# The second unit of a recommendation tower's first layer, laid out in on-chip memory like the first

## Chip, cores and metric

The kernel runs on the 8 cores of one Trainium2 chip. Each core works on 64 of the 512 batch rows and nothing is exchanged between cores. The metric is the device time in microseconds of the slowest core. Engines are called TensorE (PE in the rows), VectorE (DVE), ScalarE (ACT), GpSimd (POOL) and SyncE (SP, whose queue issues the direct DMAs).

## The reference

For each batch row, 39 embedding rows of 16 floats are looked up, one in each of 39 tables. They form x0 (batch x 39 x 16). Two "CIN" layers follow, each a bilinear form over pairs of fields:

```python
out = jnp.einsum('bhd,bmd,shm->bsd', xk, x0, W) + b[None, :, None]
return jax.nn.relu(out)
# x1 = layer(x0, x0, W1, b1);  x2 = layer(x0, x1, W2, b2)   (128 outputs each)
# z = concat(x1.sum(-1), x2.sum(-1));  h = concat(z, dense_ctx)
# y = (relu(relu(h @ W_top1 + b_top1) @ W_top2 + b_top2)) @ W_top3
```

## The kernel before, in words

A core's 64 batch rows times 16 give 1,024 columns, cut into 8 tiles of 128. Tiles are grouped into five units (`UNIT_TILES = (1, 1, 2, 2, 2)`, line 11): unit 0 is tile 0, unit 1 is tile 1, units 2, 3 and 4 are tiles 2-3, 4-5 and 6-7. Fields are padded from 39 to 40.

**Layer 1.** All pairs of fields are formed as x0[m] times x0[m + shift], for 21 shifts, three shifts at a time on 3 x 40 = 120 partitions, so 7 products a unit. A unit needs `near` (x0 three times, one copy under the other) and `far` (x0 rotated by the shift, 7 pieces). VectorE multiplies near by far (`multiply_pairs`, line 622), TensorE sums the 7 products with folded weights (`layer1`, line 396), and ScalarE applies bias and relu twice (`relu_x1`, line 549), once rounded to a high part and once in full; VectorE takes the difference, the low part (`split_lo`, line 634).

**How near and far are made.** Rows are fetched by indirect DMAs of 128 rows each from GpSimd (`gather`, line 320). Unit 0 takes three gathers. Its rows stay on chip: VectorE spreads and masks them (line 695), TensorE lays them out as near with one-hot matrices (line 374), ScalarE copies near out of PSUM (line 593), and TensorE makes the far pieces by 7 more products with constant matrices (`lay_out_first`, lines 369 to 386). The other units go through device memory: SyncE stores the gathered rows into a scratch tensor (`store_rows`, line 250: first, once the first gathers are in, those fields that are wanted a second time behind the fortieth; then, once all gathers are in, the whole unit) and loads them back (`spread_factors`, line 273) as one near DMA with a leading repeat of 3 (line 278) and 3 or 6 far DMAs (line 282). Unit 1 takes three gathers, units 2, 3 and 4 five each. For a unit of two tiles near is 120 KB and far 840 KB.

**Layer 2.** For each tile, TensorE multiplies x1 by w2 in ten groups of four fields (the last of three): each group is high x high and high x low (`layer2_upper`, lines 432 and 433) and low x high (line 437). The result of a group, 128 x 512, is scaled by x0 and summed: groups marked "A" by ScalarE (line 567), whose products GpSimd adds up (`add_products`, line 328), groups marked "V" by VectorE (line 659). w2 comes in five chunks of 1,024 columns (the last is shorter); each is rounded on ScalarE (`split_hi`, line 578) and its rest taken on VectorE (`split_w2_lo`, line 677). `sum_x2` (line 440) transposes and sums a tile's parts in the next tile's group 6. A small dense network (`mlp`, line 470) ends the kernel.

**What sets the order.** Each engine's program is written out by hand. The tables `T_AT`, `X0_AT`, `PAIRS_AT`, `L1_AT`, `RELU_AT` and `LO_AT` (lines 77 to 82) say behind which group of a unit the next unit's transposition of near (line 392), its x0 copy, its products, its layer-1 matmuls, its relu and its low part stand in each engine's stream; an engine that waits there holds everything behind it. GpSimd gathers units 0 and 1 at once, waits for the end of unit 0's layer 1 (line 347), gathers unit 2, and then runs the additions of each tile, with the ten gathers of units 3 and 4 behind single additions: 4 in tile 0, 3 in tile 1, 3 in tile 2 (`GATHERS_BEHIND`, line 90). So unit 3's fifth gather stands behind tile 1's first addition, and the tenth behind tile 2's third. SyncE loads w2's chunks 0 and 1 once GpSimd has issued unit 0's gathers, 2 and 3 after unit 1's, and chunk 4 behind unit 1's stores.

## Time and profile before

| what | us |
|---|---|
| median of 3 runs | 121.37 (120.16 to 122.09) |
| the profiled execution | 120.45 |
| its span on the slowest core, core 3 | 118.7 |
| spans of the eight cores | 108.1 to 118.7 |

| engine, core 3 | busy us | share of the span |
|---|---|---|
| TensorE | 101.5 | 86% |
| GpSimd | 72.7 | 61% |
| VectorE | 67.6 | 57% |
| ScalarE | 66.1 | 56% |

The profile is one execution, in which every core has its own trace; the page is that of the slowest. Times in it count from the core's own first instruction. Busy shares are over the whole span; an idle time is only worth something where the chain of waits passes through it. A granted clock of 1.00 is TensorE's 2.4 GHz, 0.50 is 1.2 GHz.

### The profile page before, as it was taken

Reading aid. Unit: us, or ns where it says so; the run is one execution under the profiler, and the core shown is the slowest. Engines: PE = TensorE matmul, PEld = TensorE weight load, DVE = VectorE, ACT = ScalarE, POOL = GpSimd, SP = SyncE. Lnnn points to the kernel's source line nnn. Section 1 sums busy time; section 2 is a strip of 40 time slices with the busy share of each in tenths; the row PEclk is TensorE's granted clock in tenths of the full one; section 3 lists DMA queues with packets and bytes.
Section 4 is the critical chain, followed back from the end, with each engine's and each line's share of the span. In section 5 each row is a group of like instructions: output and inputs, shape, how many; then the busy total and the mean of one; then the engine's idle time right before and its main releaser. Section 6 shows DMA issues by size and latency. Waiting matters only on the chain.

```text
span 118.7 us, 1626 instructions; the slowest of 8 cores (108.1 to 118.7 us)
## 1 busy us (share of the span) xinstructions
PE 101.5 (86%) x467; PEld 81.3 (69%) x467; DVE 67.6 (57%) x192; ACT 66.1 (56%) x221; POOL 72.7 (61%) x65
## 2 busy tenths in 40 slices
PE   5998989557479998079997999839999999999993
PEld 5785876336257885067875787627888888887991
DVE  0007469669919735204999855079666487764110
ACT  4000758870534748135783798903749896896211
POOL 1784038989994999507995498740826879484000
PEclk9999999999985999977999999986999999999955
DMA  3799976511362012560101049940000000000000
GB/s 29 161 201 236 348 153 187 137 16 17 90 216 53 1 16 9 115 194 20 17 3 16 4 122 240 209 128 0 0 0 8 0 3 0 0 0 0 0 6 0
DMA packets 11158, 8.76 MB, mean 74 GB/s; under 512 B 5149, under 2 KB 10077, under 8 KB 11149
## 3 DMA queue, kind: packets, MB, share of 16 engines
q1 hardware_dynamic: 10477, 8.48, 29.5%
q0 software_dynamic: 672, 0.17, 1.7%
q8 instruction: 4, 0.07, 0.2%
q14 instruction: 5, 0.04, 0.1%
HBM read 8.42 MB, written 0.23 MB: 73 GB/s over the span
## 4 chain that ended last, share of the span: by engine, by line
PE 50%; DMA 30%; POOL 11%; issue 3%; ACT 2%; SPq 1%; DVE 1%; POOLq 0%; DVEq 0%
DMA near<-x_scratch 10%; PE x_ps L367 8%; DMA far<-x_scratch 8%; DMA rows<-table,ids_sb 7%; DMA x_scratch<-rows 6%; POOL rows L323 6%; PE ya L437 5%; PE x_ps L400 5%; PE ya L432 5%; PE ya L433 5%; POOL psum_g L340 5%; PE yv L432 3%; PE yv L437 3%; PE yv L433 3%; PE yv L490 3%
## 5 line engine op out<-in xcount | busy, mean ns | idle before, releaser
L567 ACT ACTIVATE prod<-ya,x 128x128 f32<-128x128 f32 x187 | 52.5, 378 | 20.2 <-PE ya L437 18.9
L340 POOL TENSOR_TENSOR psum_g<-psum_g,prod 128x512 f32<-128x512 f32 x29 | 37.6, 1295 | 9.4 <-ACT prod L567 7.1
L659 DVE SCALAR_TENSOR_TENSOR acc<-yv,x,acc 128x128 f32<-128x128 f32 x109 | 30.9, 340 | 9.7 <-PE yv L437 9.7
L323 POOL DMA_INDIRECT rows<-table,ids_sb x21 | 22.7, 1081 | 10.4 <-PE x_ps L400 6.2
L632 DVE TENSOR_TENSOR far<-near,far 120x256 f32<-120x256 f32 (+1 forms) x28 | 19.3, 726 | 15.8 <-DMA far<-x_scratch 15.8
L432 PE MATMUL ya<-w_hi,x_hi 128*128 128x512 f32 (+1 forms) x47 | 23.0, 490 | 0.6 <-ACT x_hi L553 0.5
L400 PE MATMUL x_ps<-far,w1s 120*128 120x256 f32 (+1 forms) x70 | 17.9, 367 | 4.9 <-DVE far L632 4.9
L340 POOL TENSOR_TENSOR psum_g<-prod 128x512 f32<-128x512 f32 x8 | 11.9, 1487 | 13.3 <-ACT prod L567 13.2
L437 PE MATMUL ya<-w_hi,x_lo 128*128 128x512 f32 (+1 forms) x47 | 19.4, 414 | 0.0
L433 PE MATMUL ya<-w_lo,x_hi 128*128 128x512 f32 (+1 forms) x47 | 19.4, 412 | 0.0
L400 PEld LDWEIGHTS x_ps<-far,w1s 120*128 120x128 f32 x70 | 11.8, 201 | 8.5 <-DVE far L632 6.7
L432 PE MATMUL yv<-w_hi,x_hi 128*128 128x512 f32 (+1 forms) x33 | 14.7, 445 | 0.0
L437 PE MATMUL yv<-w_hi,x_lo 128*128 128x512 f32 (+1 forms) x33 | 13.2, 400 | 0.0
L433 PE MATMUL yv<-w_lo,x_hi 128*128 128x512 f32 (+1 forms) x33 | 13.1, 396 | 0.0
L432 PEld LDWEIGHTS ya<-w_hi,x_hi 128*128 128x128 f32 x47 | 9.6, 204 | 3.1 <-ACT x_hi L553 1.0
L367 PE MATMUL x_ps<-warm 128*128 128x256 f32 x30 | 10.0, 507 | 1.2 <-DVE warm L682 1.2
L437 PEld LDWEIGHTS ya<-w_hi,x_lo 128*128 128x128 f32 x47 | 9.3, 198 | 2.2
L433 PEld LDWEIGHTS ya<-w_lo,x_hi 128*128 128x128 f32 x47 | 9.5, 203 | 1.5
L367 PEld LDWEIGHTS x_ps<-warm 128*128 128x128 f32 x30 | 7.7, 262 | 2.9 <-DVE warm L682 1.2
L392 PE MATMUL x_ps<-routes_sb,near 40*128 40x40 f32 x7 | 1.2, 243 | 8.0 <-DMA near<-x_scratch 8.0
L433 PEld LDWEIGHTS yv<-w_lo,x_hi 128*128 128x128 f32 x33 | 6.5, 197 | 1.3
L432 PEld LDWEIGHTS yv<-w_hi,x_hi 128*128 128x128 f32 x33 | 6.5, 197 | 1.4
(60 smaller groups left out, 80.5 us busy)
## 6 DMA issues: line engine op xcount, KB each, us to landing
w<-w_t SPq DMA_DIRECT2D x4, 512.0 KB, 6.0
far<-x_scratch SPq DMA_DIRECT2D x6, 280.0 KB
wt<-w_top SPq DMA_DIRECT2D x2, 512.0 KB, 7.3
w<-w_both SPq DMA_DIRECT2D x1, 840.0 KB
far<-x_scratch SPq DMA_DIRECT2D x3, 160.0 KB
w<-w_t SPq DMA_DIRECT2D x1, 448.0 KB
far<-x_scratch SPq DMA_DIRECT2D x3, 140.0 KB
near<-x_scratch SPq DMA_DIRECT2D x3, 120.0 KB
```

Source lines behind the costliest of these rows:

```text
L323: nc.gpsimd.indirect_dma_start(out=rows[u][0:n, j * D:(j + 1) * D], out_offset=None, in_=table, in_offset=bass.IndirectOffsetOnAxis(ap=ids ...
L340: nc.gpsimd.tensor_tensor(out, before, pr[:, j + 1, :], ALU.add).then_inc(added, 1)
L367: nc.tensor.matmul(out, warm[:, 0:P], warm[:, 0:out.shape[1]], start=True, stop=True)
L392: last = nc.tensor.transpose(x0_ps[:, q * FIELDS:(q + 1) * FIELDS], near[u][0:FIELDS, q * P:(q + 1) * P], ident)
L400: last = nc.tensor.matmul(x1_ps[:, 0:UNIT_TILES[u] * P], w1s[:, t, :], far[u][:, t, :], start=(t == 0), stop=(t == KT - 1))
L432: nc.tensor.matmul(out, hi, w2_hi[:, cols], start=True, stop=False)
L433: nc.tensor.matmul(out, hi, w2_lo[:, cols], start=False, stop=False)
L437: nc.tensor.matmul(out, x1_lo[:, tile * P:(tile + 1) * P], w2_hi[:, cols], start=False, stop=True).then_inc(yv_full if KINDS[tile][g] == " ...
L490: last = nc.tensor.matmul(h2_ps[c], wt2[:, k, c * P:(c + 1) * P], hid1[:, k, :], start=(k == 0), stop=(k == C1 - 1))
L567: last = nc.scalar.activation(prod[:, tile % PROD_BUFS, k, j * S:(j + 1) * S], bank[:, j * S:(j + 1) * S], ACT.Copy, scale=x0_scalar(tile, ...
L632: nc.vector.tensor_tensor(far[u][:, t, :], near[u][:], factors, ALU.mult).then_inc(pairs_done, 1)
L659: nc.vector.scalar_tensor_tensor(out=half, in0=y, scalar=x, in1=half, op0=ALU.mult, op1=ALU.add).then_inc(macs, 1)
```

## The change

The second unit (tile 1) no longer goes through device memory. Units 0 and 1 together have 640 rows, which are fetched by five full gathers, where three and three stood; the third gather holds rows of both (its lower 64 partitions unit 0's, its upper 64 unit 1's). Each has a semaphore of its own. Unit 1's near is laid out by three matmuls behind unit 0's layer 1, copied by ScalarE, and its far pieces are made by TensorE in tile 0, four behind group 1 and three behind group 2; VectorE multiplies straight from PSUM, and unit 1's seven layer-1 matmuls stand behind tile 0's groups 6 and 7. The preparation of unit 2 moves from groups 0 to 7 of tile 1 to groups 4 to 9.

GpSimd issues one of unit 2's gathers early, then, before it waits for the end of unit 0's layer 1, takes the low part of w2's chunk 0, which VectorE did. ScalarE rounds chunk 2 ahead of unit 0's relu, where it stood behind it. SyncE loads chunks 2, 3 and 4 together, and the identity matrix behind them. The rows of units 2 to 4 are stored in three parts (the early gathers twice, then the rest alone), and near is loaded by three DMAs, one for each copy.

```diff
-    T_AT = [4, 0, 1, 1]
-    X0_AT = [4, 0, 2, 2]
-    PAIRS_AT = [[2] * KT, [0, 0, 1, 2, 2, 2, 2]] + [[1, 2, 4, 5, 7, 8, 9]] * 2
-    L1_AT = [[7, 7, 7, 8, 8, 8, 8], [3, 4, 5, 6, 6, 7, 7]] + [[6, 7, 8, 10, 11, 12, 13]] * 2
-    RELU_AT = [8, 8, 14, 14]
-    LO_AT = [8, 8, 15, 15]
+    SPREAD_AT = [1, 2]
+    FAR_HEAD = GM
+    T_AT = [None, 4, 1, 1]
+    X0_AT = [0, 4, 2, 2]
+    PAIRS_AT = [[0] * FAR_HEAD + [1] * (KT - FAR_HEAD), [4, 4, 5, 6, 6, 6, 6]] + [[1, 2, 4, 5, 7, 8, 9]] * 2
+    L1_AT = [[6, 6, 6, 6, 7, 7, 7], [7, 7, 8, 8, 9, 9, 9]] + [[6, 7, 8, 10, 11, 12, 13]] * 2
+    RELU_AT = [7, 9, 14, 14]
+    LO_AT = [7, 9, 15, 15]
     P1_AT = 5
 
     FAR_PARTS = [[(0, KT // 2), (KT // 2, KT)] if u == 2 else [(0, KT)] for u in range(UNITS)]
     FAR_FIRSTS = [[first for first, _ in parts] for parts in FAR_PARTS]
 
-    GATHERS_FIRST = 3
-    GATHERS_AHEAD = 0
+    THIRD_EARLY = 1
     GATHERS_BEHIND = [4, 3, 3] + [0] * (TILES - 3)
-    assert GATHERS_AHEAD + sum(GATHERS_BEHIND) == sum(n for _, _, n in SHAPES[GATHERS_FIRST:])
+    assert sum(GATHERS_BEHIND) == sum(n for _, _, n in SHAPES[ON_CHIP + 1:])
...
-    W2_AFTER_ROWS = [0, 1], [2, 3]
-    W2_AFTER_STORE = [4]
-    W2_HEAD = 2
-    W2_HI_AT, W2_LO_AT = [0, 1], [0, 1, 2]
+    W2_AFTER_ROWS = [0, 1], [2, 3, 4]
+    W2_HEAD = 3
+    W2_HI_AT, W2_LO_AT = [0, 1], [1, 2]
...
+        near_ps = [yv[u][0:KR, 0:P] for u in range(ON_CHIP)]
...
+        far_ps = [[ya[t // FAR_PER_BANK][0:KR, t % FAR_PER_BANK * P:(t % FAR_PER_BANK + 1) * P] for t in range(KT)],
+                  [(yv[V_RING - 1] if t < FAR_HEAD else x1_ps)[0:KR, t % FAR_HEAD * P:(t % FAR_HEAD + 1) * P]
+                   for t in range(KT)]]
...
+                early = early_gathers(u)
+                assert gathers * fields == FIELDS
+
+                def store(first, end, field):
+                    to = bass.AP(scratch[u].tensor, field * un, [[D, P], [P * D, end - first], [1, D]])
+                    sp.dma_start(to, rows[u][:, first * D:end * D].rearrange("p (j d) -> p j d", d=D)
                                  ).then_inc(scratch_in[u], 16)
-                else:
-                    for g in range(again):
-                        first = max(0, ahead - g * fields)
-                        n = min(fields, SHIFTS - 1 - g * fields) - first
-                        to = bass.AP(scratch[u].tensor, (FIELDS + g * fields + first) * un, [[D, n * batch], [1, D]])
-                        sp.dma_start(to, rows[u][first * batch:(first + n) * batch, g * D:(g + 1) * D]
-                                     ).then_inc(scratch_in[u], 16)
-                sp.wait_ge(rows_in[u], 16 * (gathers - early_gathers(u)))
-                to = bass.AP(scratch[u].tensor, 0, [[D, P], [P * D, gathers], [1, D]])
-                sp.dma_start(to, rows[u][:].rearrange("p (j d) -> p j d", d=D)).then_inc(scratch_in[u], 16)
-                return 2 if ahead == 0 else again + 1
+
+                sp.wait_ge(rows_early[u], 16 * early)
+                store(0, early, FIELDS)
+                store(0, early, 0)
+                sp.wait_ge(rows_in[u], 16 * (gathers - early))
+                store(early, gathers, early * fields)
+                return 3
...
-                sp.dma_start(near[u][:], bass.AP(scratch[u].tensor, 0, [[0, KS], [un, FIELDS], [1, un]])
-                             ).then_inc(near_in[u], 16)
+                for k in range(KS):
+                    sp.dma_start(near[u][k * FIELDS:(k + 1) * FIELDS, :],
+                                 bass.AP(scratch[u].tensor, 0, [[un, FIELDS], [1, un]])).then_inc(near_in[u], 16)
...
+            sp.dma_start(eye_sb[:], eye).then_inc(eye_in, 16)
...
+            for j in range(FIRST_GATHERS):
+                gather_first(j)
+                if j == PIECES[0][-1][0]:
+                    nc.gpsimd.memset(asked[:, 0:1], 0.0).then_inc(rows_asked, 1)
+                if j == FIRST_GATHERS - 1:
+                    nc.gpsimd.memset(asked[:, 1:2], 0.0).then_inc(rows_asked, 1)
+            for j in range(THIRD_EARLY):
+                gather(ON_CHIP, j)
+            pool.wait_ge(w2_hi_set, 1)
+            nc.gpsimd.tensor_tensor(w2_lo[:, w2_chunks[0]], w2[:, w2_chunks[0]], w2_hi[:, w2_chunks[0]],
+                                    ALU.subtract).then_inc(w2_lo_first, 1)
+            pool.wait_ge(l1_done, 1)
+            for j in range(THIRD_EARLY, SHAPES[ON_CHIP][2]):
+                gather(ON_CHIP, j)
+            later = [(u, j) for u in range(ON_CHIP + 1, UNITS) for j in range(SHAPES[u][2])]
...
+            def lay_out_near(u):
+                for j, lo, hi in PIECES[u]:
+                    pe.wait_ge(masked_set, j + 1)
+                    last = nc.tensor.matmul(near_ps[u], picks[lo:hi, j].rearrange("p k m -> p (k m)"),
+                                            masked[lo:hi, j].rearrange("p b d -> p (b d)"),
+                                            start=(j == PIECES[u][0][0]), stop=(j == PIECES[u][-1][0]))
+                last.then_inc(near_full, 1)
+            def spread_far(u, first, end, per_signal):
+                x0m = near[u][0:FIELDS, :]
+                for t in range(first, end):
+                    last = nc.tensor.matmul(far_ps[u][t], spread_sb[:, t, :], x0m, start=True, stop=True)
+                    if (t + 1) % per_signal == 0 or t == KT - 1:
+                        last.then_inc(far_full, 1)
+            def transpose_first(u):
+                nc.tensor.transpose((x0_ps if u else first_x0_ps)[:, 0:FIELDS], near[u][0:FIELDS, :],
+                                    ident).then_inc(x0_full, 1)
             def lay_out_first():
+                lay_out_near(0)
                 warm_up(WARM_UPS[2])
                 pe.wait_ge(near_set, 1)
+                spread_far(0, 0, KT, FAR_PER_BANK)
+                transpose_first(0)
+            def lay_out_second(part):
+                if part == 0:
+                    pe.wait_ge(near_set, 2)
+                    pe.wait_ge(x1_done, 1)
+                    transpose_first(1)
+                    spread_far(1, 0, FAR_HEAD, FAR_HEAD)
+                else:
+                    pe.wait_ge(x0_set, 2)
+                    spread_far(1, FAR_HEAD, KT, KT)
...
+                    elif at == V_RING - 1:
+                        pe.wait_ge(pairs_done, KT + FAR_HEAD)
...
+            lay_out_near(1)
...
+                    if tile == 0 and g < CHUNK // (GM * S):
+                        pe.wait_ge(w2_lo_first, 1)
+                    elif tile == 0:
+                        pe.wait_ge(w2_lo_set, GM * g * S // CHUNK)
...
+                    if tile == 0 and g in SPREAD_AT:
+                        lay_out_second(SPREAD_AT.index(g))
...
+            copy_near(0)
             for c in range(W2_HEAD):
+                if c == W2_HEAD - 1:
+                    copy_x0(0)
                 split_hi(c)
-            copy_x0(0)
             act.wait_ge(bias_in, 16)
             relu_x1(0)
-            split_hi(W2_HEAD)
+            copy_near(1)
...
+            shared = PIECES[1][0][0] + 1
+            set_picks(0, shared)
...
+            for j in range(shared):
+                mask(j)
+            set_picks(shared, FIRST_GATHERS)
             for t in range(KT):
                 multiply_pairs(0, t)
-            split_w2_lo(0)
+            for j in range(shared, FIRST_GATHERS):
+                mask(j)
+            split_w2_lo(1)
             split_lo(0)
-            split_w2_lo(1)
+            split_w2_lo(2)
```

## Rows read from the trace of the kernel before

**Rows 1.** Spans of the cores, three of eight.

```profile
core 3: 118.7 us, clock 0.934
core 4: 111.4 us, clock 0.980
...
core 7: 108.4 us, clock 0.984
```

**Rows 2.** The page: TensorE's granted clock in tenths over 40 slices; the chain by line.

```profile
PEclk9999999999985999977999999986999999999955
...
DMA near<-x_scratch 10%; PE x_ps L367 8%; DMA far<-x_scratch 8%; DMA rows<-table,ids_sb 7%; DMA x_scratch<-rows 6%; POOL rows L323 6%; PE ya L437 5%; PE x_ps L400 5%; PE ya L432 5%; PE ya L433 5%; POOL psum_g L340 5%; PE yv L432 3%; PE yv L437 3%; PE yv L433 3%; PE yv L490 3%
```

**Rows 3.** Chain of waits, core 3: start us, us, what.

```profile
12.82 1.72 PE ya L383 x14
...
34.46 0.23 PE ya L437
...
35.03 0.43 PE ya L432
...
40.62 2.46 DMA rows<-table,ids_sb
...
45.02 6.00 DMA near<-x_scratch
...
68.80 9.04 DMA far<-x_scratch
```

**Rows 4.** TensorE, core 3: start us, us, engine, line, out<-in, xcount, [idle before <-releaser].

```profile
30.25 0.50 PE L432 MATMUL ya<-w_hi,x_hi 128*128 128x512 f32 x1
```

**Rows 5.** TensorE, core 3, the transposition of unit 3's near.

```profile
51.06 0.32 PE L392 MATMUL x_ps<-routes_sb,near 40*128 40x40 f32 x2 [4.10 <-DMA near<-x_scratch]
```

**Rows 6.** The same transposition on core 4.

```profile
46.99 0.31 PE L392 MATMUL x_ps<-routes_sb,near 40*128 40x40 f32 x2 [0.69 <-DMA near<-x_scratch]
```

**Rows 7.** The same transposition on core 7.

```profile
46.53 0.31 PE L392 MATMUL x_ps<-routes_sb,near 40*128 40x40 f32 x2 [0.41 <-DMA near<-x_scratch]
```

**Rows 8.** GpSimd, core 3, 12 to 46 us.

```profile
16.61 0.94 POOL L323 DMA_INDIRECT rows<-table,ids_sb  x1 [6.19 <-PE x_ps L400]
...
20.82 2.83 POOL L323 DMA_INDIRECT rows<-table,ids_sb  x1 [0.27 <-issue]
...
24.89 1.27 POOL L340 TENSOR_TENSOR psum_g<-prod 128x512 f32<-128x512 f32 x1
...
34.69 1.30 POOL L340 TENSOR_TENSOR psum_g<-psum_g,prod 128x512 f32<-128x512 f32 x1
37.56 2.90 POOL L340 TENSOR_TENSOR psum_g<-prod 128x512 f32<-128x512 f32 x1 [1.58 <-ACT prod L567]
```

**Rows 9.** GpSimd, core 4: unit 3's fifth gather.

```profile
38.07 0.96 POOL L323 DMA_INDIRECT rows<-table,ids_sb  x1 [0.15 <-POOL psum_g L340]
```

**Rows 10.** VectorE, core 3, 9 to 24 us.

```profile
13.56 1.48 DVE L632 TENSOR_TENSOR far<-near,ya 120x128 f32<-120x128 f32 x7 [2.19 <-PE ya L383]
14.96 1.22 DVE L679 TENSOR_TENSOR w_lo<-w,w_hi 128x1024 fp32r<-128x1024 f32 x1
```

**Rows 11.** VectorE, core 3, three of unit 3's products.

```profile
54.91 0.86 DVE L632 TENSOR_TENSOR far<-near,far 120x256 f32<-120x256 f32 x2 [6.72 <-DMA far<-x_scratch]
...
58.25 2.19 DVE L632 TENSOR_TENSOR far<-near,far 120x256 f32<-120x256 f32 x1
...
64.98 0.41 DVE L632 TENSOR_TENSOR far<-near,far 120x256 f32<-120x256 f32 x1
```

**Rows 12.** ScalarE, core 3, rounding of w2's chunks 1 and 2.

```profile
13.89 1.05 ACT L580 CAST w_hi<-w 128x1024 fp32r<-128x1024 f32 x1 [0.45 <-DMA w<-w_t]
...
16.95 1.05 ACT L580 CAST w_hi<-w 128x1024 fp32r<-128x1024 f32 x1
```

**Rows 13.** SyncE's queue, core 3: unit 3's far loads.

```profile
45.78 1.57 SPq L282 DMA_DIRECT2D far<-x_scratch  x3
```

**Rows 14.** SyncE's queue, core 4: unit 3's near load.

```profile
42.20 0.71 SPq L278 DMA_DIRECT2D near<-x_scratch  x1
```

138 lines of the change are left out of this document (59 added, 79 removed).

## Prediction, made before the changed kernel was run

> **What bounds the kernel.** I read the spans of the cores first, because the metric is the slowest of eight. They lie far apart, 108.4 to 118.7 us [rows 1]: some cores run an early course (core 4, core 7), others a late one (core 3). Then the page's chain: a tenth of core 3's span is the load of near, 8% far, 7% the gathers, 6% the stores [rows 2]. So the chain alternates between TensorE and round trips through device memory. Third, the chain in order of time and each engine's timeline, to find what starts each round trip. For unit 3 it is GpSimd's stream: unit 2's gathers start when unit 0's layer 1 is done (16.61), tile 0's additions run from 24.89 to 35.99, tile 1's first waits for ScalarE's products until 37.56 and takes 2.90 [rows 8], and the fifth gather, behind it, is issued at 40.62. Landing, store and near load (6.00) follow [rows 3], and TensorE stands 4.10 us until 51.06 [rows 5]. On core 4 the same gather goes out at 38.07 [rows 9] and the transposition is at 46.99, on core 7 at 46.53 [rows 6, 7]. From there to the end core 3 needs 118.7 - 51.06 = 67.6 us, core 4 111.4 - 47.0 = 64.4, core 7 108.4 - 46.5 = 61.9. The late core also waits 9.04 us for unit 4's far [rows 3]. The early cores have a tail that is nearly all TensorE work, so for every core the question is when unit 3's near is there, and for late cores how much of the excess goes.
>
> **Head (before 17 us).** One gather fewer is issued ahead of the pause (0.95 + 0.27 us on GpSimd); unit 2's first takes its place, so GpSimd is free at about the same time and one gather is gone from the stretch after 16.6. In the pause, 6.19 us long [rows 8], GpSimd takes chunk 0's low part: 1,024 columns, twice an addition of 512 (1.30, rows 8), so 2.6. Were each half to meet VectorE as the addition of 2.90 did [rows 8], it would be 5.8; it starts ahead of what it meets there, so I take 2.6. Chunk 0 is rounded right ahead of 13.89 [rows 12], say 13.5; done by 16.1 to 16.5, inside the pause or 0.1 over it. Lower bound: nothing. VectorE loses 1.22 us [rows 10]. It gains two masks and a copy, each about the size of one of the seven products in 1.48 us [rows 10], the copy while it stands 2.19 us.
>
> The masks of gathers 4 and 5 follow unit 0's products (13.56 + 1.48 = 15.04) and read two operands from on-chip memory, as GpSimd's subtraction does. The rows show what such a meeting costs: a product that takes 0.41 takes 2.19 beside GpSimd, an addition 2.90 for 1.30 [rows 11, 8]. So I let the masks wait for 16.1 and end at 16.5. The three near matmuls (six instructions at 1.72 / 14 = 0.123 [rows 3], 0.74) then run 16.4 to 17.2. Without the meeting they would end at 17.1, so this costs 0.1 as placed. The Trainium skill, "SBUF — State Buffer", Who interferes with whom, says it as a rule: a VectorE instruction with two SBUF inputs contends with a GpSimd one that reads SBUF, and the second to issue blocks fully. By that rule the sum stands as taken; by shared bandwidth it would be 0.1 less.
>
> ScalarE rounds chunk 2 (1.05) ahead of the relu instead of at 16.95 [rows 12]. After chunk 1 (14.94) and the x0 copy it would run 15.2 to 16.2 and end before layer 1 does at 16.34, if the chunk is there. That is the one new wait on the path: chunk 1 itself was waited for by 0.45 [rows 12], and chunk 2 is only known to be there at 16.95. Bounds: 0, or 16.95 + 1.05 - 16.34 = 1.7 later for the relu. It is asked for one gather (1.2) sooner, which brings the upper bound to 0.5. I take 0, the nearer end. Behind this relu stand unit 1's near copy and the products.
>
> **Tile 0.** It starts at 17.3 instead of 16.9. TensorE gains a transposition and 14 spreading matmuls, 1.72 + 0.1 [rows 3], and keeps unit 1's 14 layer-1 matmuls (1.8). Ten groups of three matmuls at 0.23 for 512 columns give 6.8. So tile 0 ends at 17.3 + 1.8 + 1.8 + 6.8 = 27.7. Its covers: chunk 0's part is done, VectorE has chunk 1 by 17.7, chunk 2 by 19.2, then four products from PSUM (7 cost 1.48, rows 10), group 1, chunk 3 by 22.9, three products by 23.6, chunk 4 by 24.8, each ahead of its matmuls. Unit 1's relu is at 26.4 to 27.0. **Tile 1 starts at 27.7 against 30.25 [rows 4], 2.5 us earlier**, with no stand of TensorE before it. All of unit 1's stores and loads go from SyncE's queue and the DMA engines; chunks 3 and 4 and the identity move up there.
>
> **GpSimd.** Four gathers from 16.6. Each costs 0.94 + 0.27, but beside VectorE's splits one took 2.83 [rows 8]. With two stretched the last ends at 22.3, against 24.85. Additions then wait for the second product group: ScalarE has chunks 3 and 4 ahead of it and ends it at 23.5. So additions start at 23.5 instead of 24.89; with all gathers stretched they start at 24.5. Four gathers and five additions take 35.99 - 24.89 = 11.1, giving 34.6. TensorE waits in tile 1's group 6 (reached at 32.8) until then for the sum of tile 0, 1.8 us; unit 2's products (near there at about 31, far at 33 to 35) and layer 1 follow, and tile 2 starts near 41, reaching unit 3's transposition at 42.3. Tile 1's first addition no longer waits for products (done at 31.7), runs 34.7 to 36.0, and **the fifth gather goes out at 36.1, against 40.62 on core 3 and 38.07 on core 4**. Bounds for the addition: 1.3 and 2.9 [rows 8]; I take 1.3 since the products that it meets on VectorE mostly lie ahead of it.
>
> **Store and loads.** From gather to near load passes 45.02 - 40.62 = 4.4 [rows 3] or 42.20 - 38.07 = 4.1 [rows 9, 14]. The last store carries two gathers of five instead of all; the early part is stored in time that waits anyway. I keep 4.2. Near: 6.00 [rows 3] or 46.99 - 42.20 = 4.8 [rows 14, 6]. Three issues take 3 x 0.52 [rows 13] instead of 0.71 [rows 14], 0.85 more, and spread the same bytes. Bounds: 6.0 + 0.85, and 3.7 (below). I take 5.0. Near is there at 36.1 + 4.2 + 5.0 = **45.3**.
>
> **Sum.** The slowest core gets the tail of core 4, 64.4: 45.3 + 64.4 = 109.7. The profiled execution took 120.45 for a span of 118.7, so 1.75 lies around it: **111.5 against 120.45, a gain of 9.0**. Of it 4.5 come from the gather, 1.2 from near, 3.2 from the tail, as unit 4's loads start earlier and TensorE work covers them. The median of the runs shown is 0.9 above the profiled execution, so I expect a median of **112.4** against 121.37.
>
> **Rivals.**
>
> *Near comes sooner.* On core 3 near's 120 KB land at 51.02 and far's 840 KB, behind it, at 54.91 [rows 3, 11]: 3.9 us, a rate at which near would take 0.6. Three issues (1.57, rows 13), a round trip (a gather lands 2.46 - 0.95 = 1.5 behind its issue, rows 3) and 0.6 give 3.7: near at 44.0, total 110.2, median 111.1. The Trainium skill, "DMA: Bandwidth & Descriptors", Rules for kernel authors, says that an outermost dimension of three copies confines a transfer to three engines. It agrees with these rows. Against it: landing also grew on the late core, for the same shape. Chance 0.17.
>
> *A late course remains.* The addition takes 2.9, near 6.0 and the tail 67.6: 34.7 + 2.9 + 0.1 + 4.4 + 6.0 + 67.6 = 115.7, median 118.4. For it: one late core in eight is enough, and core 3's far took 9.04. Against it: lateness grew out of the halved clock after the stands at 33 us, which go. Chance 0.19, from 115.5 to 118.9.
>
> *No change.* The gathers of unit 2 stay stretched to 24.8, chunk 2 arrives late (1.7), and unit 3's near stays at 49 or later on some core: 49.5 + 67.6 + 1.75 + 0.9 = 119.8. Against it: it needs both. Chance 0.11.
>
> *Slower: the clock.* TensorE now stands in tile 1 (1.8) and at unit 3's transposition (3.0) on every core. At 1.2 GHz a matmul of 512 columns takes 0.43, not 0.23 [rows 3], so a tile costs 5.8 more. The clock fell in two slices after such a stand on core 3 [rows 2]. The gain of 9 and the 2% need 11.4, so it decides from two whole tiles at half clock beyond those of now: 112.4 + 12 = 124.4. Against it: the falls were each shorter than a tile. Chance 0.05.
>
> **Numbers.** The forecast has 0.48 (111.1 to 115.5), the rivals 0.17, 0.19, 0.11 and 0.05. About 2% is what a measurement of this kernel tells from no change: below 118.9 is faster, above 123.8 slower. That gives 0.84, 0.11, 0.05. The range takes in near at its fastest with core 7's tail (44.0 + 61.9 + 2.6 = 108.5) and the late course, 118.5.
>
> **What would show it.** Tile 1's first high x high matmul near 27.7. GpSimd's subtraction of about 2.6 between 13.5 and 16.5. Chunk 2's rounding ahead of the relu with no wait. The fifth gather of unit 3 near 36 on all cores, the first transposition in tile 2 near 45, and spans that lie closer together. It is wrong if the fifth gather stays behind 38, if near still takes 6 us, or if unit 4's far is waited for as long as now.

## The result, and the profile after

The changed kernel took 117.4 us (median of four runs, 116.11 to 120.4) against 120.92 for the kernel before in the same measurement: a ratio of 0.967, 95% interval 0.957 to 0.977. It is faster, by 3.3%, where 7.4% was forecast (112.4 us). A ratio with an interval, here and below, is of those executions alone in which neither half of the chip's cores ran slower than the other at a lower clock, while medians are over all executions, so this ratio is not 117.4 / 120.92 = 0.971. The profiled execution took 116.11 us, 1.9 more than its longest span.

The spans, first. They answer to [rows 1]:

```profile
core 0: 107.5 us, clock 1.000
core 1: 106.9 us, clock 1.000
core 2: 114.2 us, clock 0.932
core 3: 107.7 us, clock 0.979
core 4: 107.0 us, clock 1.000
core 5: 110.4 us, clock 0.969
core 6: 106.9 us, clock 1.000
core 7: 107.9 us, clock 0.979
```

Six cores end at 106.9 to 107.9, sooner than the forecast's 109.7 for the slowest. Two do not, and core 2 alone makes the time. (Below, a core falls where its granted clock drops towards 0.50, and the head is the stretch ahead of tile 0.) Where its clock fell is in the table of windows (columns: window, busy time and count of TensorE, of its weight loads, VectorE, ScalarE, GpSimd, then the granted clock, DMA share, GB/s). Core 2 of the changed kernel:

```profile
11.00:14.00 3.00, 2.78 (x15) 2.22 (x16) 0.96 (x5) 1.21 (x2) 1.06 (x2) 0.87 0.95 247
14.00:17.00 3.00, 3.00 (x15) 2.82 (x15) 2.34 (x10) 1.87 (x3) 1.98 (x1) 0.50 0.99 297
17.00:20.00 3.00, 3.00 (x14) 2.54 (x12) 0.75 (x2) 1.04 (x3) 0.52 (x1) 0.50 0.47 165
20.00:23.00 3.00, 3.00 (x10) 2.51 (x10) 1.40 (x2) 0.27 (x1) 2.39 (x3) 0.50 0.14 10
```

From 14 to 23 us TensorE runs at 1.2 GHz, half its rate, while it is busy all the time (3.00 of 3.00 us). Its instructions on that core show it (start us, us, engine, line, operation):

```profile
11.22 1.07 PE L385 MATMUL yv<-masked,picks 128*120 128x128 f32 x6 [1.15 <-issue]
12.23 0.70 PE L379 MATMUL x_ps<-warm 128*128 128x256 f32 x2
12.86 3.00 PE L394 MATMUL ya<-near,spread_sb 40*120 40x128 f32 x14
15.65 0.27 PE L399 MATMUL yv<-routes_sb,near 40*128 40x40 f32 x1
15.86 3.35 PE L432 MATMUL x_ps<-far,w1s 120*128 120x128 f32 x14
19.14 1.92 PE L385 MATMUL yv<-masked,picks 64*120 64x128 f32 x6
20.71 0.78 PE L467 MATMUL ya<-w_hi,x_hi 128*128 128x512 f32 x1
```

The fourteen spreading matmuls take 3.00 here and 1.79 on core 1, in the same view; tile 0 starts at 20.71. On core 1, whose clock stays at 1.00, the second unit's lay-out ends and tile 0 starts four microseconds sooner:

```profile
15.86 1.10 PE L385 MATMUL yv<-masked,picks 64*120 64x128 f32 x6
16.72 0.48 PE L467 MATMUL ya<-w_hi,x_hi 128*128 128x512 f32 x1
```

The gap is handed on: unit 3's transposition is at 49.47 on core 2 and 44.19 on core 1, the ends at 114.2 and 106.9. From tile 0's first matmul to that transposition pass 27.5 us on each of the seven other cores and 28.8 on core 2, which is still at half clock when the tile begins. So in this kernel what a core loses ahead of tile 0 is still lost at unit 3.

What came before the fall: core 2 and core 5, the two that fell in the head, are the two whose first lay-out matmul comes last, at 11.22 and 11.49, behind stands of 1.15 and 1.54 us (a stand is a stretch in which TensorE has nothing to do). On the other six it comes at 10.09 to 10.98, behind stands of 0.75 to 1.18. The length of the stand alone does not tell them apart. What comes ahead of a late lay-out can be read on VectorE: its first copy waits for the load of `routes_sb`, the one-hot matrices. Core 2, which fell, and core 4, which did not:

```profile
9.35 0.53 DVE L731 COPY picks<-routes_sb 128x360 f32<-128x360 f32 x1 [8.20 <-DMA routes_sb<-routes]
...
8.67 0.53 DVE L731 COPY picks<-routes_sb 128x360 f32<-128x360 f32 x1 [7.52 <-DMA routes_sb<-routes]
```

The copy starts at 8.21 to 9.61 on the eight cores, the fold of w1 and the masks follow it without a gap, and the first lay-out matmul comes 1.9 us behind the copy's start on every one of them.

Core 1 shows what the change does on a core that keeps its clock. Its GpSimd, answering to [rows 8, 9], has the subtraction of w2's first chunk and the fifth gather:

```profile
13.33 2.37 POOL L363 TENSOR_TENSOR w_lo<-w,w_hi 128x1024 fp32r<-128x1024 f32 x1 [2.34 <-ACT w_hi L620]
16.21 1.81 POOL L332 DMA_INDIRECT rows<-table,ids_sb  x1 [0.51 <-PE x_ps L432]
...
34.43 1.27 POOL L349 TENSOR_TENSOR psum_g<-prod 128x512 f32<-128x512 f32 x1
35.87 0.97 POOL L332 DMA_INDIRECT rows<-table,ids_sb  x1 [0.16 <-POOL psum_g L349]
```

Tile 1 starts at 27.54, without a stand. Its ScalarE rounds chunk 2 ahead of the relu of unit 0 without a wait, and reaches the relus of units 1 and 2 at 26.51 and 42.08:

```profile
27.54 0.39 PE L467 MATMUL ya<-w_hi,x_hi 128*128 128x512 f32 x1
...
15.29 1.05 ACT L620 CAST w_hi<-w 128x1024 fp32r<-128x1024 f32 x1
16.24 0.36 ACT L593 ACTIVATE x_hi<-x_ps,b_sb 128x128 fp32r<-128x128 f32 x1
...
26.51 0.37 ACT L593 ACTIVATE x_hi<-x_ps,b_sb 128x128 fp32r<-128x128 f32 x1 [1.48 <-PE x_ps L432]
...
42.08 0.47 ACT L593 ACTIVATE x_hi<-x_ps,b_sb 128x256 fp32r<-128x256 f32 x1 [3.17 <-PE x_ps L432]
```

On six of the other seven cores the rounding waits 0.21 to 1.42 us for chunk 2's load, most on core 7, where it holds the relu until 16.97, 1.7 us behind the end of layer 1:

```profile
16.02 1.04 ACT L620 CAST w_hi<-w 128x1024 fp32r<-128x1024 f32 x1 [1.42 <-DMA w<-w_t]
```

On core 4 of the kernel before the relus of units 1 and 2 came at 29.56 and 43.00. So 3.05 us are won at tile 1 and 0.9 are left at tile 2. Unit 2's seven products on VectorE, on core 1, are where they go:

```profile
31.94 0.76 DVE L677 TENSOR_TENSOR far<-near,far 120x256 f32<-120x256 f32 x2 [0.28 <-DMA far<-x_scratch]
32.81 3.19 DVE L677 TENSOR_TENSOR far<-near,far 120x256 f32<-120x256 f32 x1
36.96 4.24 DVE L677 TENSOR_TENSOR far<-near,far 120x256 f32<-120x256 f32 x4
```

They take from 31.94 to 41.20, and one alone takes 0.41 [rows 11]. On core 4 of the kernel before they started 3 us later, at 34.94 behind a wait of 2.77 for far, and their last five ended no later than here, at 40.98:

```profile
37.32 3.66 DVE L632 TENSOR_TENSOR far<-near,far 120x256 f32<-120x256 f32 x5
```

Unit 3's transposition follows without a wait for near:

```profile
44.19 0.31 PE L424 MATMUL x_ps<-routes_sb,near 40*128 40x40 f32 x2
```

### The profile page after: what moved, and what is told of

The parts are those of the page before. It is cut to its first block, busy times and chain, and to the rows that moved or that the text cites. A ratio compares the mean times of both kernels' runs of the same rounds, so it can differ in the third digit from the quotient of the medians.

```text
span 114.2 us, 1672 instructions; the slowest of 8 cores (106.9 to 114.2 us)
## 1 busy us (share of the span) xinstructions
PE 104.1 (91%) x487; PEld 83.4 (73%) x487; DVE 70.3 (62%) x194; ACT 66.1 (58%) x222; POOL 72.1 (63%) x65
## 4 chain that ended last, share of the span: by engine, by line
PE 65%; DMA 12%; DVE 10%; POOL 5%; issue 3%; SPq 1%; ACT 1%; POOLq 0%; DVEq 0%
PE x_ps L432 9%; DVE far L677 8%; PE x_ps L379 8%; DMA far<-x_scratch 7%; PE ya L467 7%; PE ya L472 6%; PE ya L468 6%; PE yv L467 4%; PE yv L472 4%; PE yv L468 4%; POOL psum_g L349 3%; DMA rows<-table,ids_sb 3%; PE yv L525 3%; PE ya L394 3%; PE yv L385 3%
## 5 line engine op out<-in xcount | busy, mean ns | idle before, releaser
L677 DVE TENSOR_TENSOR far<-near,far 120x256 f32<-120x256 f32 x21 | 20.2, 984 | 6.4 <-DMA far<-x_scratch 6.4
L467 PE MATMUL ya<-w_hi,x_hi 128*128 128x512 f32 (+1 forms) x47 | 21.6, 459 | 0.6 <-ACT x_hi L593 0.6
L332 POOL DMA_INDIRECT rows<-table,ids_sb x15 | 16.4, 1095 | 6.2 <-PE x_ps L432 3.5
L472 PE MATMUL ya<-w_hi,x_lo 128*128 128x512 f32 (+1 forms) x47 | 18.7, 399 | 0.0
L468 PE MATMUL ya<-w_lo,x_hi 128*128 128x512 f32 (+1 forms) x47 | 18.7, 398 | 0.0
L349 POOL TENSOR_TENSOR psum_g<-prod 128x512 f32<-128x512 f32 x8 | 10.3, 1292 | 13.1 <-ACT prod L607 13.1
L467 PEld LDWEIGHTS ya<-w_hi,x_hi 128*128 128x128 f32 x47 | 9.0, 191 | 2.4 <-ACT x_hi L593 1.0
L468 PEld LDWEIGHTS ya<-w_lo,x_hi 128*128 128x128 f32 x47 | 9.0, 192 | 1.2
L472 PEld LDWEIGHTS yv<-w_hi,x_lo 128*128 128x128 f32 x33 | 6.3, 192 | 1.2
```

What stands on the lines that cost most here:

```text
L332: nc.gpsimd.indirect_dma_start(out=rows[u][:, j * D:(j + 1) * D], out_offset=None, in_=table, in_offset=bass.IndirectOffsetOnAxis(ap=ids_s ...
L349: nc.gpsimd.tensor_tensor(out, before, pr[:, j + 1, :], ALU.add).then_inc(added, 1)
L467: nc.tensor.matmul(out, hi, w2_hi[:, cols], start=True, stop=False)
L468: nc.tensor.matmul(out, hi, w2_lo[:, cols], start=False, stop=False)
L472: nc.tensor.matmul(out, x1_lo[:, tile * P:(tile + 1) * P], w2_hi[:, cols], start=False, stop=True).then_inc(yv_full if KINDS[tile][g] == " ...
L677: nc.vector.tensor_tensor(far[u][:, t, :], near[u][:], factors, ALU.mult).then_inc(pairs_done, 1)
```

## The experiments

Two theories. **The clock**: the slowest core is set by falls of the granted clock in the head, so the forecast's account is right for a core without a fall and wrong for the slowest of eight. **The work**: what the change moves is worth less than forecast on every core, because unit 2's products meet GpSimd's additions, or because near or the gather is hidden anyway.

Each kernel ran beside the kernel before on its chip. There were four groups, each on one chip. The levels of the chips differ, so kernels of different groups are compared by the ratio of the medians over all their executions, which carries no interval.

Some of the edits are to the warm-up: ahead of the lay-out TensorE runs matmuls of 256 columns whose results nobody uses, ten at the start, four once GpSimd has issued unit 0's gathers, and one behind the first lay-out (`WARM_UPS`).

```
group kernel                                median  before   ratio
1     changed, again                        116.86  120.95   0.966
1     changed, 4 more warm-ups              115.44  120.95   0.954
1     changed, fold behind the masks        115.36  120.95   0.954
1     before + new transfers                118.24  120.95   0.978
2     changed + both clock edits            111.60  121.84   0.916
2     before + transfers + clock edits      114.43  121.84   0.939
2     changed, additions cut to 16 columns  110.69  121.84   0.908
2     changed + clock edits, 4 additions    111.40  121.84   0.914
3     before + clock edits                  119.35  123.35   0.968
3     changed + clock edits, near in one    116.59  123.35   0.945
3     changed + clock edits, gathers 5,3,2  113.24  123.35   0.918
3     last, 4 additions, 3 more warm-ups    110.60  123.35   0.897
4     changed, 4 warm-ups fewer             123.59  122.06   1.013
```

**The changed kernel again, and more warm-up.** The first is the changed kernel as it is; the second has this edit:

```diff
-    WARM_UPS, WARM_COLS = (10, 4, 1), 256
+    WARM_UPS, WARM_COLS = (10, 8, 1), 256
```

> The changed kernel again, to see how its cores spread. Theory C (the clock in the head): most cores end near 107 us, and in each execution one to four cores lose half the clock somewhere and end at 110 to 115; in the profile those cores show a granted clock of 0.5 between 13 and 23 us and reach unit 3's transposition 3 to 5 us later than the rest. Rival T (transfers): the slow cores keep their clock and wait longer for near or far. Rival D (VectorE meets GpSimd): all cores are alike and the time is set by tile 1's products; no core stands out by more than 2 us.

> Four more warm-up matmul pairs between the issue of the gathers and the first lay-out matmul, which fill TensorE's stand of 0.75 to 1.54 us there. Theory C with the stand ahead of the lay-out as its cause: no core at 0.5 between 13 and 23 us, all spans 107 to 109, 3 to 5% faster than the changed kernel. If the fall has another cause, falls in the head stay as frequent and the time stays within 1%. Rivals T and D: no change, 0 to 0.3 us slower.

The changed kernel gave a ratio of 0.966 (0.936 to 0.997). In its second profile cores 1, 3, 4 and 7 fell to 0.5 between 11 and 23 us; their first lay-out matmuls came at 11.18 to 11.80, those of the other four at 10.42 to 10.64. With eight warm-ups only core 7 fell, from 14.9 us on, and it ended at 113.1 where the other seven ended at 106.8 to 108.7.

**The fold moved.** VectorE folds the two halves of w1 behind the masks instead of ahead of them:

```diff
-            nc.vector.tensor_tensor(w1s[:], w1[:, 0], w1[:, 1], ALU.add).then_inc(w1_fold, 1)
             for j in range(shared):
                 mask(j)
             set_picks(shared, FIRST_GATHERS)
+            nc.vector.tensor_tensor(w1s[:], w1[:, 0], w1[:, 1], ALU.add).then_inc(w1_fold, 1)
```

> VectorE folds w1 (1.08 us) behind the masks instead of ahead of them, so the lay-out of near starts about 1.0 us earlier if the rows are there, and TensorE's stand shrinks to 0.1 to 0.5. Theory C: head about 0.9 us earlier on every core and no falls, spans 106 to 107.5, 4 to 6% faster than the changed kernel. Theory D or T alone: 0.9 us faster at most, 0.8%. If the rows are not there yet, the masks wait for them and nothing is gained.

115.36 us, 0.968 (0.934 to 1.003): by itself within the noise, but in its profile no core fell in the head; the lay-outs began at 9.84 to 10.97. Its slowest core, 4, was at full clock until 42 us and reached unit 3's transposition at 47.95, after products of unit 2 that had waited 0.88 for far: a fall is not the only way to be late.

**The transfers alone.** The kernel before with near in three issues and the stores in three parts, the second unit still through device memory.

> The kernel before with the near loads in three DMAs and, for the units of two tiles, rows stored in three parts: that part of the change alone. My prediction's rival (near comes sooner): near lands 3.7 to 4 us behind its issue instead of 4.6 to 6.0, unit 3's transposition comes 1 to 2 us earlier, 1 to 2% faster than the kernel before. As I took it: 0 to 1%. If the third part of the gain of the change is here, more than 2%.

0.988 (0.979 to 0.997), five cores fallen in the head, the other three at 106.7 to 108.3. Cores without a fall in the head end no later than with the whole change, where the six took 106.9 to 107.9. The fifth gather of core 4 went out at 36.53 and the relus of units 1 and 2 came at 28.89 and 42.33. So the on-chip unit gives 2.4 us at tile 1, and 0.25 of it are left at tile 2. The gather itself gains as little: 36.53 to 36.95 on these three cores, 35.87 to 36.95 on the six of the changed kernel.

**Both clock edits.** The fold moved and WARM_UPS at (10, 7, 1), in the changed kernel, then in the kernel with the transfers alone, then in the kernel before.

> The changed kernel with two edits that are meant to hold TensorE's clock through the head: the fold of w1 on VectorE moved behind the masks, so that the first lay-out matmuls come sooner, and three more warm-up matmuls ahead of them. Theory A (the slowest core is set by granted clocks of 0.5 between 11 and 23 us, on cores whose first lay-out matmul comes late): no core shows a clock near 0.5 in 14 to 23 us, spans lie between 106 and 109, slowest core about 108.5, time about 110.5 and at most 113, ratio to the kernel before at or under 0.94. Theory B (the slow cores are late for another reason, such as unit 4's far or a shared load, and the clock only follows): slow cores of 112 to 114 remain, time about 116. Theory C (in between: the fall only moves to a later stand, in tile 1 or at unit 3's transposition): no fall before 23 us, but one or more cores with a clock under 0.95 behind it, time 113 to 115.

> The kernel before with the same two edits for the clock, and with near in three issues and the stores in three parts; so it is the run above without the on-chip lay-out of unit 2's predecessor (the second unit still goes through device memory, six gathers) and without GpSimd's split. It prices the on-chip part alone. Theory A (tile 1 starts 2.4 us sooner by the on-chip part, but unit 2's products beside GpSimd's additions take it back): the undisturbed cores end 0.5 to 1.2 us later than in the run above, 107 to 108.5; tile 2 starts within 0.5 us of it. Theory B (the forecast's own account, the on-chip part moves the fifth gather and all behind it by 2 us or more): the undisturbed cores end 2 us or more later, 109 or over. On the clock: the fall at 33 us, after the stand for unit 1's near, was seen on some cores of the kernel before; if it is the stand there that costs, some cores here still fall behind 30 us and the time is 115 to 118; if the falls of the head were what mattered, time 111 to 113.

> The kernel before with the two edits for the clock alone (w1's fold behind the masks, three more warm-up matmuls); transfers and stores as before. It completes the square of four: change or not, clock edits or not (111.6 with both, 116.9 with the change alone, 121.4 with neither). Theory A (the clock falls of the head are a cost of both kernels, and the change's own worth is about 9%, hidden under them): the edits give the kernel before little by themselves, since it also falls behind 26 us after the stand for unit 1's near: time 118 to 120. Theory B (the two edits are worth the same 5 us in either kernel, and the change is worth 4% anywhere): time 116 to 117. The run with transfers and stores added took 114.4; so by A these are worth 4 to 5 us once the clock of the head is held, by B 2 to 2.5.

The first gave **111.6 us, a ratio of 0.913 (0.903 to 0.923)**, with these spans, the longest three and the shortest:

```profile
core 3: 109.7 us, clock 0.984
core 4: 109.0 us, clock 1.000
core 5: 106.1 us, clock 1.000
...
core 7: 108.2 us, clock 0.984
```

The cores at full clock are about where they were (106.1 to 109.0); those of 110 to 114 us are gone. Three matmuls that compute nothing and an instruction moved give 5.2% (0.966 to 0.916), and the intervals of the two, 0.936 to 0.997 and 0.903 to 0.923, do not meet: the clock theory holds. Each edit by itself gave 1.2% (0.954). It is not complete: core 3 still fell between 14 and 20 us behind a stand of 0.70 us for ScalarE's near copy, although its lay-out began at 10.43. So a late first matmul is not the only thing that goes before a fall.

The other two complete the square. Without the clock edits the transfers give 2.2% (1.2% by the ratio with its interval) and the whole change 3.4%; with them 2.9% and 5.3%. The edits give 3.2% to the kernel before, 3.9% with the transfers, 5.2% to the changed one. Neither theory of the third run fits alone: the edits help the kernel before too, and the change seems to be worth more under them. How much more is not settled, as the four corners come from three chips and the kernel before with the edits has no interval. The granted clocks fit it: with the edits the kernel before fell on seven of eight cores between 20 and 38 us, as did the one with the transfers on seven, where TensorE stands for unit 1's near, for its products or for unit 2's near; the changed kernel, whose unit 1 needs no round trip, fell on none there. So what the on-chip unit gives over the transfers seems to be fewer falls on the slow cores; on a core that keeps its clock it gave hardly anything.

**The kernel before once more**, to see whether its head falls as well:

> The kernel before once more, for a second profile. Theory A (the kernel before has the same falls of the clock in its head, the profile shown of it was one without): at least one core shows a clock near 0.5 in 14 to 23 us, on a core whose first lay-out matmul starts at 11.2 us or later, beside the falls behind 26 us. Theory B (the falls of the head came with the change): all cores at 1.00 to 20 us, falls only behind 26 us, as in the profile shown.

It does. The profile read for the forecast was one in which no core fell ahead of 20 us; in this one core 6, which ended at 118.6, falls there:

```profile
11.00:14.00 3.00, 2.67 (x17) 2.12 (x18) 0.81 (x5) 1.31 (x2) 0.00 (x0) 0.99 0.96 328
14.00:17.00 3.00, 3.00 (x15) 2.81 (x15) 2.50 (x8) 1.24 (x2) 0.00 (x0) 0.50 0.81 280
17.00:20.00 3.00, 2.48 (x11) 2.09 (x10) 0.51 (x2) 1.17 (x3) 0.94 (x1) 0.50 0.71 190
20.00:23.00 3.00, 3.00 (x9) 2.35 (x8) 2.83 (x5) 1.54 (x6) 2.42 (x2) 0.50 0.59 156
```

Cores 0, 2, 4 and 6 fell from 13 to 14 us on, with lay-outs at 11.14 to 11.38; cores 1, 3, 5 and 7 began at 10.22 to 10.47 and did not fall there, but later. Where the clock fell is known for these two executions alone. But the mean clock of the slowest core was 0.934 in the one read for the forecast and 0.890 in this one, and 0.833 to 0.928 in each of the 36 executions of the kernel before that ran beside the experiments, so the one read was the mild one.

**Warm-up taken away.** The changed kernel with four warm-up matmuls fewer, of 256 columns each:

```diff
-    WARM_UPS, WARM_COLS = (10, 4, 1), 256
+    WARM_UPS, WARM_COLS = (10, 0, 1), 256
```

> The changed kernel with the four warm-up matmuls ahead of the first lay-out that are not waited for taken out (10 and 1 stay), everything else as changed: the opposite edit to the run with eight. Theory A (the length of TensorE's stand before the first lay-out matmul decides whether the clock falls behind it): the stand grows by 0.9 us on every core, so most cores, six or more of eight, show 0.5 in 14 to 23 us, even those that begin the lay-out early; the slowest core ends at 114 to 116, time 117 to 119.5, ratio 0.975 to 0.99. Theory B (the falls go by chip and by run, not by the stand): two to five cores fall, as in the changed kernel itself, ratio 0.96 to 0.97.

Six of eight cores fell, behind stands of 2.26 to 3.63 us; the two that did not had the shortest, 2.25 and 1.80. So the edit works in both directions in these profiles, though neither the stand nor the start of the lay-out tells alone which core falls: with four warm-ups, stands of 1.15 and 1.54 went before the falls. The time, 123.6 us, is above what was expected and about that of the kernel before. It rests on two executions and has no interval, so its size is not shown. In the one profiled core 5 stayed at 0.50 from 14 to 30 us, fell again at 50, and ended at 122.7. Its head:

```profile
10.67 1.24 PE L385 MATMUL yv<-masked,picks 128*120 128x128 f32 x6 [3.21 <-DVE masked L737]
11.84 1.22 PE L379 MATMUL x_ps<-warm 128*128 128x256 f32 x2
12.99 3.34 PE L394 MATMUL ya<-near,spread_sb 40*120 40x128 f32 x14
```

**GpSimd's additions cut.** The changed kernel with its additions on 16 of 512 columns, which leaves out most of the sums:

```diff
-                nc.gpsimd.tensor_tensor(out, before, pr[:, j + 1, :], ALU.add).then_inc(added, 1)
+                nc.gpsimd.tensor_tensor(out[:, 0:16], before[:, 0:16], pr[:, j + 1, 0:16], ALU.add).then_inc(added, 1)
```

> The changed kernel with GpSimd's additions of products cut to 16 of their 512 columns, on a buffer set to zero at the start; most of GpSimd's sums are left out, the order and number of instructions and all waits stay. Theory A (the 2.4 us of tile 1's earlier start are lost because VectorE's seven products of unit 2 meet GpSimd's additions): the seven products of unit 2 on VectorE take 3 to 5 us in place of 9.3, tile 2 starts 2.5 us or more sooner (first relu of unit 2 near 39.5 in place of 42.1), the fifth gather of unit 3 goes out well before 36 (GpSimd's stream then waits for products alone, near 32) and unit 3's transposition is near 42. Theory B (unit 2's far or the stores set tile 2's start): the products still end near 41 and tile 2's start moves by under 0.5 us. Undisturbed cores: 103 to 105 by A, about 106.5 by B.

Unit 2's products on core 1, answering to those of the changed kernel above, and the relu that follows:

```profile
33.13 0.76 DVE L680 TENSOR_TENSOR far<-near,far 120x256 f32<-120x256 f32 x2 [0.87 <-DMA far<-x_scratch]
...
34.00 0.42 DVE L680 TENSOR_TENSOR far<-near,far 120x256 f32<-120x256 f32 x1
...
35.53 1.46 DVE L680 TENSOR_TENSOR far<-near,far 120x256 f32<-120x256 f32 x4
```

```profile
27.61 0.37 ACT L596 ACTIVATE x_hi<-x_ps,b_sb 128x128 fp32r<-128x128 f32 x1 [2.58 <-PE x_ps L435]
...
39.27 0.47 ACT L596 ACTIVATE x_hi<-x_ps,b_sb 128x256 fp32r<-128x256 f32 x1 [0.79 <-PE x_ps L435]
```

3.9 us from first to last in place of 9.3; tile 2's relu 2.8 us sooner though tile 1's is 1.1 later; unit 3's transposition at 41.40; cores without a fall at 101.5 to 102.9. Between the two relus pass 11.7 us in place of 15.6. So the additions take the gain of tile 1. In what way is shown in part: the products shrink by 5.4 us, and in the changed kernel TensorE's last wait before tile 2's relu is for them (0.76 until 40.91). But its stand of 1.59 until 34.63, for GpSimd's sum of tile 0, is gone as well, and the shorter stream of GpSimd helps later tiles, so neither the 3.9 nor the 5 us at the end are the meeting's alone.

**Near in one issue**, all else as with both clock edits:

> The changed kernel with the two edits for the clock, and near loaded by one issue per unit with an outermost dimension of three copies, as in the kernel before, in place of three issues. Theory A (near in three issues lands in under 3.5 us and unit 3's transposition no longer waits for it; in one issue it lands in 4.5 to 6): TensorE waits for near at unit 3's transposition again, which comes at 45 to 46.5 in place of 43.8 to 45.7, about 1 us later, and unit 2's products start 1 to 2 us later; undisturbed cores end at 107.5 to 109 and the time is 112.5 to 114. Theory B (near's landing is hidden in any case behind unit 2's products and GpSimd's stream): within 0.5 us of 111.6.

0.945 against 0.916, more than expected. Six cores now wait for unit 3's near; core 5 issues it at 41.81 and gets it at 48.21, 6.4 us later:

```profile
48.21 0.31 PE L423 MATMUL x_ps<-routes_sb,near 40*128 40x40 f32 x2 [2.09 <-DMA near<-x_scratch]
```

With three issues every core uses it without a wait 4.3 to 4.6 us behind the first issue. Core 5, at full clock throughout, ends at 112.3, core 3 at 106.6. The other two, cores 0 and 1, reach the transposition as late, at 48.77 and 49.98, and do not wait for near there: their products of unit 2 had waited 1.83 and 2.13 us for far. So the 3% are the price of the one issue in every unit, not of unit 3's near alone.

**Fewer additions, and the gather ahead.** Three attempts at something better, on top of both clock edits: four additions instead of five in tiles 0 and 1; the gathers behind tiles 0, 1, 2 ordered 5, 3, 2; and the latter with four additions in tile 1 and three more warm-ups.

> The kernel of the first run of this group (changed kernel with the two edits for the clock), with one addition fewer on GpSimd in tiles 0 and 1: the last product of those tiles goes to TensorE, four more transposing matmuls of 128 columns each (about 0.3 us per tile), whose results are summed in the bank. Theory A (GpSimd's stream sets the fifth gather and its additions stretch VectorE's products): fifth gather 1.3 us or more earlier (near 34.6), tile 2's start 0.5 to 1 us earlier, the third unit's transposition earlier by 1 us or so; undisturbed cores 105 to 106.5, 0.5 to 1 us under the first run of the group, less 0.6 us for the added matmuls. Theory B (the tail is bound by TensorE and the added matmuls cost what the earlier gather gives): within 0.3 us of the first run.

> The changed kernel with the two edits for the clock, and one change of order on GpSimd: the gathers behind tiles 0, 1 and 2 are 5, 3, 2 in place of 4, 3, 3, so unit 3's fifth gather goes out behind tile 0's last addition and ahead of tile 1's first. Theory A (the fifth gather's time sets unit 3's transposition): the gather goes out 1.3 us sooner, at 34.5 to 35.9, and the transposition at 42.5 to 44.5, undisturbed cores end 0.5 to 1.2 us sooner, at 105.5 to 107, time about 110.8. Theory B (tile 2's start, bound by unit 2's products beside the additions, sets the transposition now): the gather moves, the transposition and the spans stay within 0.3 us of 111.6.

> The run above with one addition fewer in tile 1 on GpSimd (its last product goes through TensorE) and three warm-up matmuls more (13 before the first lay-out in place of 10 in all stages of the head), meant as the version to keep. Theory A (the remaining fall, on one core at 14 us, comes from a lay-out that is later than the warm-up reaches; and the shorter GpSimd stream brings unit 4's gathers sooner): no core under 0.95 in 14 to 23 us, undisturbed cores at 105 to 106.5, time 110 to 110.8. Theory B (the falls that remain are not of the head, and TensorE's own work bounds the tail): within 0.5 us of 111.4.

With four additions the fifth gather went out at 35.2 to 36.5 (35.5 to 38.0 with five), and cores at full clock ended at 105.1 to 106.2, about 1 us sooner; the median moved by 0.2. The new order put the gather at 35.3 to 36.9. From tile 0's first matmul to unit 3's transposition now pass 26.3 us on seven of eight cores, as with four additions, in place of 27.5: the earlier transposition of its first theory is there, but the ratio does not show it (0.918). The last kernel has lay-outs at 11.62 to 12.95, behind warm-ups that now outlast the masks, and no core fell ahead of 100 us. It took **110.6 us (109.8 to 111.54), the lowest ratio, 0.897**, although its lay-outs come 1.3 to 1.5 us later than with seven warm-ups. It is faster than both kernels; that it beats the one with 111.6 on another chip by 2% rests on the ratio of medians alone.

## Why the prediction was wrong, step by step

**The step that failed** is in the sum: "The slowest core gets the tail of core 4, 64.4", with near at 45.3 for whichever core that is, and the fifth gather "near 36 on all cores". It rests on the sentence that "lateness grew out of the halved clock after the stands at 33 us, which go". The stand for near at 33 us and the falls behind it did go. But the falls in the head were not in the one profile, are in the kernel before as well, and stayed: core 2 reached the transposition at 49.47 instead of 45.3, 4.2 us late, and had a tail of 64.7, as taken. That is 114.2 against 109.7, the whole miss of the profiled execution to 0.1; the median adds 1.3 where 0.9 was allowed.

**The rival "a late course remains"** had the time in its band (115.5 to 118.9), by other steps: its addition of 2.9, its near of 6.0 and its tail of 67.6 are not in the trace. "No change" and "slower: the clock" did not come. The last one looked for the clock in the stands of tile 1 and of unit 3; it fell before tile 0, in the part costed to a tenth of a microsecond.

That the head's clock is the cause, and not a companion of it, rests on the run with both clock edits: its slowest core ends at 109.7, where two profiles of the changed kernel have 114.2 and 113.3, though tile 0 starts no earlier with the edits on a core that keeps its clock (16.30 to 18.18 against 16.47 to 17.76).

**Head: one size missed.** On core 1 the subtraction took 2.37 (2.6 taken) from 13.33; the two masks beside it 14.56 to 16.05 (16.5 taken). Chunk 2's rounding was taken at 0, with 0.5 as its bound. The relu comes 0.3 us behind the end of layer 1 on core 1, but 0.6 to 1.7 on the five others without a fall, where it came 0.1 behind on core 3 of the kernel before (on the two that fell it hides behind layer 1). Tile 0 starts at 16.72 to 17.76 on the six, for the 17.3 of the forecast, and only because layer 1 itself ends earlier on some of them. Tile 1 starts at 27.54 on core 1 (27.7 forecast), and unit 1's relus lie at 26.51 to 27.59 (26.4 to 27.0 forecast).

**GpSimd: the time right, the cause in part.** The fifth gather went out at 35.87 to 36.95 on six cores (36.1 forecast), on the fallen cores 2 and 5 at 41.13 and 39.82. But the transfers alone put it at 36.53 to 36.95 on cores that kept their clock, so little of the 4.5 us that the sum books for it belongs to the on-chip unit.

**Tile 2: mis-sized by 1.6.** "Starts near 41"; its first matmul is at 42.61 on core 1, behind the relu of 42.08. The working let unit 2's products run at their own length between 33 and 35. It used the price of the meeting, 2.19 for 0.41 [rows 11], for the masks and not for the products, which meet an addition at every turn. The Trainium skill, "SBUF — State Buffer", Who interferes with whom, states the rule for just these two: a VectorE instruction with two SBUF inputs against a GpSimd one that reads SBUF. The traces agree with that rule: 9.3 us beside the additions, 3.9 without most of them.

**Near: mis-sized the other way.** 5.0 was taken and 3.7 was a rival. Three issues, with the additions cut, land within 3.2 us on core 3 (no wait at 41.77 for an issue at 38.62) and in 3.9 on core 2 (a wait of 0.50 until 43.10 for one at 39.22). The two errors nearly cancel: the transposition is at 44.2 to 45.3 on the six unfallen cores, against 45.3, but set by tile 2's start and not by near.

**Tail: too long by 1.3 to 2.2 where the clock holds.** 62.7 on core 1 (106.9 - 44.19), 62.2 to 63.1 on the six, against 64.4. The slowest core, 2, had 64.7, so there the term came out by luck; why its tail is longer is not known.

So a core without a fall ran 1.8 to 2.8 us better than forecast, and with the head's clock held the changed kernel took 111.6 against the 112.4 forecast. That nearness is not the forecast's merit: it compared with a kernel before whose own falls in the head it did not know, and against that kernel with the same edits the change is worth 5.3%, not 7.4%.

What stays open: why the load of `routes_sb`, issued at 1.7 us on every core, lets the copy start at 8.2 us on one core and 9.6 on another, and differently in each execution. No run moved or shortened that load. Nor is it known why, at like starts and stands, one core falls and another does not.

## What to carry to other kernels

When the time is that of the slowest of several cores, look for what makes cores differ before costing what they share, and take more than one profile of the kernel before: a fall of the clock that one execution lacks can be there in the next. Cost the stretch at the start of the matmul work as if its clock could halve: here three matmuls that compute nothing and one instruction moved, so that TensorE stands less before the first real matmul, gave 5.2% where the change that they were added to had given 3.4%. Compare the cores that kept their clock on their own: there the on-chip unit was worth next to nothing over the transfers. And when a transfer or an engine is relieved, price what next sits beside what: a saving of 3 us at tile 1 was 0.9 at tile 2, while seven products ran into additions on the neighbouring engine.

## What the runs showed of the hardware

- The fourteen spreading matmuls took 1.79 us on the six cores at a granted clock of 1.00, 3.00 on core 2 and 3.34 on core 5, whose clock went to 0.50 during them.
- With four warm-up matmuls of 256 columns taken away six of eight cores fell in the head, where two and four had in the two profiles of the changed kernel; the ratio went from 0.966 to 1.013, in two executions. On the slowest core the clock fell behind 11 us and was not back at full before 30.
- The same 120 KB of near, from device memory, landed within 3.2 to 3.9 us behind its first issue as three issues of 40 KB (cores 3 and 2 of the run with the additions cut), and 4.6 to 6.4 us as one with an outermost dimension of three (cores 3 and 5 of the run with near in one issue).
- A product of 256 columns on VectorE that takes 0.41 us alone took 3.19 beside two additions on GpSimd (core 1, 32.81 to 36.00), which took 1.27 each: here the whole cost of the meeting fell on VectorE, where in [rows 8] an addition had paid.
- The load of `routes_sb`, issued at 1.7 us, let VectorE's first copy start at 8.21 us on core 7 and 9.61 on core 5 of one execution.
